# Layer norm from token rows with transposes on TensorE, and expert weights loaded in the first block

### What is the reference?

```python
xn = _layernorm(x, axis=-1)                       # (x - mean) / sqrt(var + eps)
x = x + _attn_ref(xn, ...) + _ffn_ref(xn, ...)

# attn: rmsnorm(xn) * w -> v projection, selective scan, gated causal attention
xn2 = rmsnorm(xn, norm_w)
v  = silu(xn2 @ v_w.T + v_b)
mx = silu(s6(xn2, xproj_w, dt_w, dt_b, A_log, D_p))
...
# ffn: shared expert, and 64 experts of 512 slots each, top 8 by router logits
shared = (_silu(gu[:, :Is]) * gu[:, Is:] @ shared_down_w) * jax.nn.sigmoid(x @ shared_gate_w)
buf = jnp.zeros((E, CAPACITY + 1, H)).at[e_flat, slot].set(x[tok])
gu_e = jnp.einsum('ech,ehf->ecf', buf, expert_gate_up_w)
out_e = jnp.einsum('eci,eih->ech', _silu(gu_e[..., :I]) * gu_e[..., I:], expert_down_w)
```

### Which lines change?

ST loads go to 11 buffers of token rows and not 7; the transposed copy of x is no longer loaded. ScalarE normalizes each token tile twice, to bf16 for the gather source and in place in float32. TensorE transposes the float32 tiles, ScalarE copies the result to xnT (bf16), VectorE multiplies it by norm_w and the spread second scale into x2c, and GpSimd copies x2c to x2T. Only one of three statistics is spread by matmul. The constants are issued half from SP, half from ScalarE, behind the first x_own loads. The buffers of the second block are laid out anew so that the weights of experts 0 and 1 (down) and 0 to 2 (gate and up) and the first L are loaded in the first block.

```diff
@@ layout
+    s_xn += [Region(ar, at_xc + q * D, D).f32(D) for q in range(8)]
+    NX = len(s_xn)
...
@@ block.sync
-            if i < 2:
-                s.wait_ge(S("xnT_act"), i + 1)
-                for h in range(2):
-                    s.dma_start(out=s_xc[i][:, :, h * 256:(h + 1) * 256], in_=din["xr0"]...)
+        def load_x(s, i):
+            for k in range(4 * i, 4 * i + 4):
+                if k >= NX:
+                    s.wait_ge(S("ln_pe"), 8 * ((k - NX) // 4 + 1))
+                s.dma_start(out=s_xn[k % NX], in_=x_own[k * 128:(k + 1) * 128, :]).then_inc(S(f"x_in{k % NX}"), 16)
...
+            s.wait_ge(S("up_pe"), 64)
+            s.wait_ge(S("pair_free"), turn["UP", UPS[-1]] + 1)
+            s.wait_ge(S("L_out"), 16 * 4)
+            for g in range(4):
+                s.dma_start(out=s_L[:, g, :], in_=L_d[g * 128:(g + 1) * 128, 0:1024]).then_inc(S(f"L_in{g}"), 16)
@@ block.gpsimd
-                elif what == "LN" and i == 3:
-                    g.wait_ge(S("xn_act"), NO)
-                    g.dma_start(out=s_vw, ...)
+                elif what == "LN":
+                    g.wait_ge(S("x2_dve"), 8 * (i + 1))
+                    g.tensor_copy(s_x2T[:, :, i * 512:(i + 1) * 512], s_x2c).then_inc(S("x2T_set"), 1)
+                    if i == 0:
+                        g.dma_start(out=s_vw, ...)
...
+            g.wait_ge(S("r_pe"), 64)
+            for q in range(2):
+                g.dma_start(out=s_wd[q], in_=din["edown_w"][q, :, :]...)
+            g.wait_ge(S("up_pe"), 64)
+            for q in range(3):
+                g.dma_start(out=s_wg[q], in_=din["egu_w"][q, :, :]...)
@@ block.tensor
-                        for m in range(3):
-                            t.matmul(pb[3 * (i % 2) + m][:, k * 128:(k + 1) * 128], s_onesf, s_dg[n % 6], ...)
+                        t.matmul(pb[5 * (i % 2)][:, (k % 4) * 128:(k % 4 + 1) * 128], s_onesf, s_dg[k % 6], ...)
+                elif what == "LN":
+                    t.wait_ge(S("xn_act"), 4 * (i + 1))
+                    for h in range(8):
+                        n = 8 * i + h
+                        if n >= 4:
+                            t.wait_ge(S("x2_dve"), n - 3)
+                        for k in range(4):
+                            mm = t.transpose(pb[1 + n % 4][:, k * 128:(k + 1) * 128],
+                                             s_xn[(4 * i + k) % NX][:, h * 128:(h + 1) * 128], c_ident[:, :])
+                        mm.then_inc(S("ln_pe"), 1)
@@ block.scalar
-                    a.copy(s_xnT[:, :, cols], s_xc[i % 2]).then_inc(S("xnT_act"), 1)
-                    a.copy(s_x2T[:, :, cols], s_x2c).then_inc(S("x2_act"), 1)
+                        a.activation(s_xn[kt % NX], s_xn[kt % NX], AF.Identity, bias=s_nmr[:, kt:kt + 1],
+                                     scale=s_rstd[:, kt:kt + 1]).then_inc(S("xn_act"), 1)
...
+                    a.copy(s_bcs[i % 2], pb[5 * (i % 2)][:, :]).then_inc(S("s2_act"), 1)
+                    for h in range(8):
+                        a.copy(s_xnT[:, h, cols], pb[1 + n % 4][:, :]).then_inc(S("xnT_act"), 1)
@@ block.vector
-                    v.tensor_tensor(x, x, wide[0], OP.mult).then_inc(chain, 1)
-                    v.tensor_tensor(x, x, wide[1], OP.add).then_inc(S("xnT_dve"), 1)
                     for h in range(8):
-                        v.scalar_tensor_tensor(s_x2c[:, h, :], x[:, h, :], norm_w[:, h:h + 1], pb[bk + 2][:, :],
+                        v.wait_ge(S("xnT_act"), n8 + 1)
+                        v.scalar_tensor_tensor(s_x2c[:, h, :], pb[1 + n8 % 4][:, :], norm_w[:, h:h + 1], s_bcs[i % 2],
                                                OP.mult, OP.mult).then_inc(S("x2_dve"), 1)
@@ second block, sync and gpsimd
                 if ph:
                     ...
-                s.dma_start(out=s_L[:, g, :], in_=L_d[rows, cols])
+                    s.dma_start(out=s_L[:, g, :], in_=L_d[rows, cols])
...
-            load_wg(g, 0)
-            load_wg(g, 1)
...
-                if 2 <= ex + 1 < E:
+                if 3 <= ex + 1 < E:
                     load_wg(g, ex + 1)
-                load_wd(g, ex)
+                if ex >= 2:
+                    load_wd(g, ex)
```

More of the change, by code:

```diff
@@ L237, in build_program @@
     s_dtin = A.bf(L)
+    at_xnT = A.off
     s_xnT = A.bf(8, L)
@@ L246, in build_program @@
     s_vw = A.bf(8, D)
+    at_xt = A.off
     s_xt = [A.bf(8, 256) for _ in range(4)]
@@ L249, in build_program @@
     s_xn = [A.f32(D) for _ in range(3)]
-    s_xn += [Region(ar, at_vw + q * D, D).f32(D) for q in range(4)]
+    s_xn += [Region(ar, at_xc + q * D, D).f32(D) for q in range(8)]
+    NX = len(s_xn)
     at_xnb = A.off
@@ L299, in build_program @@
     s_wgu = [o.bf(8, 256) for _ in range(4)]
+    at_w1, at_w0, at_wd = at_xnT, at_x2c, at_xt
+    s_wg = [Region(ar, q, 4096).bf(8, 1024) for q in (at_w0, at_w1, at_w1 + 4096)]
+    s_wd = [Region(ar, at_wd + 2048 * q, 2048).bf(4, 1024) for q in range(2)]
+    s_L = Region(ar, 0, 4096).f32(4, 1024)
     o = Region(ar, at_vw, 4096)
@@ L349, in store_ln @@
             s.dma_start(out=xn2T_d.rearrange("(h p) t -> p h t", p=128)[:, :, cols], in_=s_x2c).then_inc(S("x2_out"), 16)
-            if i < 2:
-                s.wait_ge(S("xnT_act"), i + 1)
-                for h in range(2):
-                    s.dma_start(out=s_xc[i][:, :, h * 256:(h + 1) * 256],
-                                in_=din["xr0"][(2 * (i + 2) + h) * 128:(2 * (i + 2) + h + 1) * 128, :].rearrange(
-                                    "p (c t) -> p c t", c=8)).then_inc(S(f"xc_in{i}"), 16)
+        def load_x(s, i):
[3 more added lines that the diff above has]
+                s.dma_start(out=s_xn[k % NX], in_=x_own[k * 128:(k + 1) * 128, :]).then_inc(S(f"x_in{k % NX}"), 16)
         def store_dn(s, k):
@@ L371, in _ @@
         def _(s):
-            for tt, src in consts:
+            load_x(s, 0)
+            for tt, src in consts[0::2]:
                 s.dma_start(out=tt[:, :], in_=src).then_inc(S("const_in"), 16)
@@ L379, in _ @@
                 if what == "ST":
[L380 to L389, removed]
+                    if i:
+                        load_x(s, i)
                 elif what == "LN":
@@ L434, in _ @@
                         loaded += 1
-                elif what == "LN" and i == 3:
-                    g.wait_ge(S("xn_act"), NO)
-                    g.dma_start(out=s_vw, in_=din["v_wT"].rearrange("(c p) d -> p c d", p=128)).then_inc(S("vw_in"), 16)
+                elif what == "LN":
+                    g.wait_ge(S("x2_dve"), 8 * (i + 1))
+                    g.tensor_copy(s_x2T[:, :, i * 512:(i + 1) * 512], s_x2c).then_inc(S("x2T_set"), 1)
+                    if i == 0:
+                        g.dma_start(out=s_vw, in_=din["v_wT"].rearrange("(c p) d -> p c d", p=128)).then_inc(S("vw_in"), 16)
                 elif what == "DT" and i == 0:
                     g.wait_ge(S("x2_out"), 16 * 4)
-                    g.wait_ge(S("x2_act"), 4)
+                    g.wait_ge(S("x2T_set"), 4)
                     for u in range(4):
@@ L455, in _ @@
                             "p (c f) -> p c f", c=8)).then_inc(S(f"wgu_in{u % 4}"), 16)
+            g.wait_ge(S("r_pe"), 64)
+            for q in range(2):
+                g.dma_start(out=s_wd[q], in_=din["edown_w"][q, :, :].rearrange("(ic p) d -> p ic d", p=128)).then_inc(S(f"wd_in{q}"), 16)
+            g.wait_ge(S("up_pe"), 64)
+            for q in range(3):
+                g.dma_start(out=s_wg[q], in_=din["egu_w"][q, :, :].rearrange("(hc p) f -> p hc f", p=128)).then_inc(S(f"wg_in{q}"), 16)
         @block.tensor
@@ L466, in _ @@
                     if i >= 2:
-                        t.wait_ge(S("x2_dve"), 8 * (i - 1))
-                    for k in range(4):
-                        for m in range(3):
[L471 to L474, removed]
+                        t.wait_ge(S("s2_act"), i - 1)
+                    for k in range(4 * i, 4 * i + 4):
+                        t.wait_ge(S("dg_act"), k + 1)
+                        t.matmul(pb[5 * (i % 2)][:, (k % 4) * 128:(k % 4 + 1) * 128], s_onesf, s_dg[k % 6],
+                                 start=True, stop=True).then_inc(S("bc_pe"), 1)
+                elif what == "LN":
[8 more added lines that the diff above has]
+                        mm.then_inc(S("ln_pe"), 1)
                 elif what == "R":
@@ L498, in _ @@
                         t.wait_ge(S("x2_dve"), 32)
+                        t.wait_ge(S("xnT_act"), 32)
                     free_pair(t, n)
-                    t.wait_ge(S("x2_act"), i + 1)
+                    t.wait_ge(S("x2T_set"), i + 1)
                     a, b = PAIR[n % 2]
@@ L507, in _ @@
                 elif what == "G":
-                    t.wait_ge(S("xnT_act"), 4)
+                    t.wait_ge(S("xnT_act"), 32)
                     t.wait_ge(S("x2_dve"), 32)
@@ L597, in _ @@
         def _(a):
+            for tt, src in consts[1::2]:
+                a.dma_start(out=tt[:, :], in_=src).then_inc(S("const_in"), 16)
```

(73 more changed lines are left out.)

### What does the profiler show before the change?

One profiled execution on the slowest core, in us unless ns is written; L12 is line 12 of the kernel. 1 busy time (PEld: TensorE's weight loads), 2 busy tenths in 40 slices (PEclk: granted clock), 3 DMA queues, 4 the chain that ended last, 5 costly groups with the idle time before them and its releaser, 6 DMA issues. The chain is left out here.

```text
span 3344.5 us, 42816 instructions; the slowest of 8 cores (3285.6 to 3344.5 us)
## 1 busy us (share of the span) xinstructions
PE 2571.3 (77%) x13713; PEld 1212.5 (36%) x13964; DVE 2237.5 (67%) x2930; ACT 1666.0 (50%) x2043; POOL 683.6 (20%) x628
## 2 busy tenths in 40 slices
PE   2146558899558899788888889987888865678787
PEld 2123224444224444344443444443444422233333
DVE  4375523431169999899999899998999952233333
ACT  3142220121057777677776777776777741224221
POOL 0000001000212222122222122221222100333222
PEclk9568778999779999999999999998999978799889
DMA  7755479642578999999999999999999958564453
GB/s 176 205 125 122 98 149 168 122 107 57 144 142 172 174 177 181 198 181 174 178 175 192 195 176 174 180 183 206 173 173 179 177 120 208 176 186 132 137 159 126
DMA packets 266609, 541.67 MB, mean 162 GB/s; under 512 B 33989, under 2 KB 51141, under 8 KB 266392
## 3 DMA queue, kind: packets, MB, share of 16 engines
q0 software_dynamic: 154496, 334.28, 57.5%
q1 hardware_dynamic: 59352, 108.16, 10.7%
q10 hardware_dynamic: 52544, 96.49, 8.3%
HBM read 717.62 MB, written 121.77 MB: 251 GB/s over the span
## 5 line engine op out<-in xcount | busy, mean ns | idle before, releaser
L1158 PE MATMUL psum<-ar 128*128 128x512 bf16 x4003 | 972.4, 382 | 192.9 <-DVE ar L1089 103.6
L1158 PEld LDWEIGHTS psum<-ar 128*128 128x128 bf16 x4096 | 378.8, 98 | 688.2 <-issue 311.8
L1012 PE MATMUL psum<-ar 128*128 128x512 bf16 x1975 | 527.7, 385 | 39.2 <-ACT ar L1020 31.5
L1039 POOL DMA_INDIRECT ar<-xn_own_d,ar x256 | 353.8, 1382 | 145.0 <-issue 76.8
L1020 ACT CAST ar<-psum 128x512 bf16<-128x512 f32 x512 | 298.4, 583 | 144.6 <-PE psum L1012 136.8
L1240 DVE TENSOR_TENSOR ar<-ar,psum 128x1024 f32<-128x1024 f32 x256 | 312.7, 1221 | 50.7 <-DVE ar L1234 50.7
L1068 ACT ACTIVATE ar<-ar,s_expA 128x1024 f32<-128x1024 f32 x256 | 294.1, 1150 | 77.0 <-ACT ar L1020 63.5
L1247 DVE TENSOR_TENSOR ar<-ar 128x1024 f32<-128x1024 f32 x256 | 313.7, 1225 | 19.2 <-DVE ar L1240 0.9
L1234 DVE TENSOR_TENSOR_SCAN ar<-ar 128x1024 f32<-128x1024 f32 x128 | 292.3, 2284 | 44.3 <-ACT ar L1068 44.3
L1228 DVE TENSOR_TENSOR ar<-ar,psum 128x1024 f32<-128x1024 f32 x256 | 311.0, 1215 | 2.6 <-PE psum L989 0.9
L1012 PEld LDWEIGHTS psum<-ar 128*128 128x128 bf16 x2048 | 200.4, 99 | 289.1 <-issue 62.5
(11 more groups left out here) (202 smaller groups left out, 2736.3 us busy)
## 6 DMA issues: line engine op xcount, KB each, us to landing
ar<-egu_w POOLq DMA_DIRECT2D x64, 2048.0 KB, 19.4
ar<-edown_w POOLq DMA_DIRECT2D x64, 1024.0 KB, 11.0
out_all<-ar ACTq DMA_DIRECT2D x256, 256.0 KB, 6.8
ar<-xr POOLq DMA_DIRECT2D x64, 512.0 KB, 13.2
ar<-x_own SPq DMA_DIRECT2D x32, 512.0 KB, 10.5
ar<-sgu_w POOLq DMA_DIRECT2D x32, 512.0 KB, 6.0
ar<-xr SPq DMA_DIRECT2D x8, 1024.0 KB, 24.0
xn2T_d<-ar SPq DMA_DIRECT2D x4, 2048.0 KB, 19.7
```

Of the source, the lines that this page charges most:

```text
L1012: mm = t.matmul(PO[:, :], s_eact[e % 2][:, i, sb * 128:(sb + 1) * 128], s_wd[e % 2][:, i, d * 512:(d + 1) * 512], start=(i == 0), stop=(i ...
L1039: g.indirect_dma_start(s_braw[ex % 2][:, sb, :], None, xn_own_d, IndirectOffsetOnAxis(s_gtT[:, gc:gc + 1], 0), bounds_check=last, oob_is_e ...
L1158: mm = t.matmul((PG, PU)[m][:, :], s_wg[ex % 3][:, h, m * 512 + ic * 128:m * 512 + (ic + 1) * 128], s_bufT[ex % 2][:, h, :], start=(h == 0 ...
```

### How fast was the old version?

| what | us |
|---|---|
| median of 3 runs | 3361.41 |
| lowest and highest | 3346.08, 3524.5 |
| profiled execution, its own time | 3346.85 |
| its span on the slowest core (core 0) | 3344.5 |
| spans of the 8 cores | 3285.6 to 3344.5 |

### Faster or slower?

Faster: a run takes 1.0% less time than it did.

The changed kernel took 3315.06 us (median of 4 runs, 3310.39 to 3325.84) beside 3357.33 us of the kernel before. The ratio is 0.9895 with a 95% interval of 0.9873 to 0.9917: 1.05% faster, some 35 us.

What follows compares the result with a forecast made beforehand. The prediction took transfers to bound the layer norm and the border's gathered rows, VectorE the expert part, its own chain the last part. Layer norm 30 + border 19 = 49 us off about 3350: 3301 us, range 3265 to 3340.

Steps and rivals of the forecast that it cites:

- The gather would land 27 us sooner by the early loads: Border to the expert part: with weights and L moved ahead into the down projection, the gather lands about 27 us sooner.
- one of full DMA engines (share 0.88): Border to the expert part: TensorE waits 40.8 us for the first gathered rows, with the DMA engines 88% busy.
- The weight loads would stretch the down projection by about 8 us: Down projection: x_own loads arrive just in time; 6 MB of weights beside them stretch its eight steps by about 8 us.
- The layer norm would win 30 us: Layer norm, first 210 us: it ends near 178 us and not at 208, 30 us saved, all on the path.
- A stage would cost 33 us and not 52, and so the end would come at 178 us: Layer norm: about 8 us statistics, 11 us ScalarE, 14 us transposes a stage, 33 us against 52; end near 178 us.
- The transposes: Layer norm: 128 added float32 transposes, about 0.44 us each at the low clock, 14 us a stage.
- The last layer norm stage would still wait for the store of xn2T: Layer norm: the last stage still waits for the store of xn2T; no size given.
- Every gain of the first block would pass to the end: After the layer norm: its 30 us is all on the path; later parts only follow, expert and last part shift unchanged.
- the border, with the down projection: Border to the expert part: gather about 27 us sooner, down projection stretched by about 8 us, net 19 us.

### Why the forecast held, and where its steps missed

The forecast was 3301 us, some 49 us gained; measured were 3315 us, and 35 to 38 us gained. The main cause of the gain is that the first gathered token rows no longer wait in GpSimd's queue behind 4 MB of expert weights. With only the early loads taken back to the second block the kernel took 3343.5 us, 28 us more than the changed one and 0.17% from the kernel before, and TensorE waited 40.73 us for those rows again and not 5.40. With the weights still in the second block but issued behind the gather it took 3325.6 us: the order alone gave 15 to 18 of the 28 us.

- *The gather would land 27 us sooner by the early loads.* Right in kind, and the size was short: the step from the down projection to the first scan step went from 67.4 to 35.2 us, so 32.2 us were won. The forecast read the wait as one of full DMA engines (share 0.88). It was mostly one of order: with the weights issued behind the gather, the wait fell to 9.9 to 15.8 us at the same bytes.
- *The weight loads would stretch the down projection by about 8 us.* Right: it went from 57.4 to 62.6 us, 5.2 us more. Its x_own loads were just in time before, and with the early loads ScalarE waits up to 20.99 us for one; without them the 57.4 us came back. The first L, which the forecast put there too, was issued only after it, at 880.7 us.
- *The layer norm would win 30 us.* This is the step that failed. It won 8.5 us (end at 199.0 and not at 207.5), and with the early loads taken back, so that the layer norm stands alone, the time is 0.17% from the kernel before, not told from nothing. What the forecast left out is that GpSimd's program order has the first layer norm stage ahead of the router's loads. The new copy and the v weights pushed the issue of three router tiles from 21.7 to 71.1 us, and VectorE stood 41.4 us for them. With only these three loads put back to the start the layer norm ended at 175.6 us, and the kernel took 3290 and 3300 us. With only the v weights moved away from in front of them the layer norm ended at 185.6 us.
- *A stage would cost 33 us and not 52, and so the end would come at 178 us.* The 175.6 us reached with the router's tiles in place are near 178, but in part by luck. Four stages of 33 us would end at 132 us, and the forecast does not say how it gets from there to 178. With the tiles in place the second and third stage still took 50 and 48 us on the slowest core, which waited 28.4 us for x_own in all (70.3 us before on core 0). The transposes were over-priced: a stage's 32 took 6.34 us and not 14, since the forecast's 0.44 us for one came from the mean length of broadcasts that overlap (96 of them kept TensorE busy for 25.9 us, 0.27 us each).
- *The last layer norm stage would still wait for the store of xn2T.* Right: 7.54 us on core 0 (10.02 before).
- *Every gain of the first block would pass to the end.* It passed through the projections, whose step is 613 us before and 615 after. Behind the border the profiles show losses that the forecast put at nothing: the expert part took 1765.5 us and not 1759.4, the last block 610.1 us and not 604.4 (medians of the cores). The first loss is not clearly one of the change: the two kernels that differ from the changed one only in the order of loads in the first block took 1759.7 and 1761.2 us there, and the one with the early loads taken back 1761.6. Behind the first 16, the scan steps away from the refills of u and L take the same in both kernels to within half a microsecond per 16; those around a refill take 109 to 123 us per 16. The traces show a pattern in this: in all six profiled kernels, and in each pair of cores 0 and 1, 2 and 3, 4 and 5, 6 and 7, the core that starts its first scan step later, counted from its own start, also takes 8 to 20 us longer for the expert part. Its cause stays open, and so does that of the last block, which took 609 us or more in all five kernels with the new layout.

So the time fell into the forecast's range with the layer norm 21.5 us short of its term, and the border, with the down projection, 8 us above its own (27.0 us net, 19 forecast).

The Trainium skill's page "DMA: Bandwidth & Descriptors", section "Rules for kernel authors", advises to issue a DMA early and to wait on it late. The border shows the gain of it, 32.2 us. The same change shows where it bites: the v weights were issued early too, and held up for 16 us tiles that were needed at once.

### What carries over to other kernels?

When work is given to an engine that also issues loads, read what stands behind it in that engine's list: each wait and copy there is a delay of all later loads, though the engine itself may look idle. In one queue put what is needed next in front of what is large, before counting bytes: here the order alone was worth 15 to 18 us of 28 at the border, and 23 us in the layer norm. And when a wait for a transfer ends in a stretch of full DMA engines, look at the stretch before it: here they had been 0.29 busy.

### What did the runs show of the hardware?

- The float32 transposes were cheaper than the 14 us a stage that the forecast had allowed. The 32 of the first stage took 6.34 us at the full granted clock, about 0.2 us each in a row, and all 128 kept TensorE busy for 24.3 us. The mean length in the profile (350 ns) is not the price of one: lengths of neighbours overlap.
- GpSimd's copy of 128x4096 from float32 to bf16 took 3.60 us, as long as ScalarE's had (3.605 us in the kernel before). Moving it cost nothing in length, only in place.
- TensorE's granted clock in the 42 us of the router wait was 0.53, near its 1.2 GHz level, after 46 us at 1.00; the border shows 0.50 in both kernels. From 920 to 2660 us it was 0.97 before and 0.99 after.
- Loads queued by one engine held each other up by their order, at the same bytes: rows gathered behind 4 MB of weights kept TensorE waiting for 37 to 44 us, issued ahead of them for 10 to 16 us, while loads of u and L from another engine's queue were in flight in both.
